# Mixer input projection as three f16 products, with mixer preparation in the expert stage and the first group's routing in the cross attention

### What does this kernel compute?

```python
# layer 0, experts, after a layer norm of the residual (2048 tokens, 32 experts, 8 chosen, 96 hidden)
logits = x @ wg.T
weights, idx = top_k(softmax(logits), 8); weights /= sum(weights)
out = sum over the chosen experts of weight * ((silu(x @ w1) * (x @ v1)) @ w2)

# layer 1, mixer (_layernorm has no weights; the mixer's own has gamma and beta)
z = _layernorm(x)
h = _layernorm(z) * gamma + beta
qkv = h @ W_in + b_in                         # 256 -> 768
# query part q; key and value parts k, v: rotary on the first 128 of 256, both divided by their norms
s = sum over the sequence of k * v
x = x + z + (0.5 * (1 + s) * q) @ W_out + b_out
```

### What was edited?

Three things are changed.

1. The statistics, norm, transposes, logits, choice and weights of the first group move from the head of the expert stage into iterations 4 to 15 of the cross attention's tile loop, with buffers held by a new class `Router`. The expert stage begins with its first chunk. Its loads change place too: the mixer's weights are loaded in the cross attention, the quantised weights after the first four `spread` chunks.
2. The folding of beta and most statistics and reciprocal deviations of the mixer move into the expert stage: statistics of group g-1 beside group g, and the beta product beside the last group.
3. In the mixer the projection has six f16 matmuls where it had two f32 ones (high x high, high x low, low x high, over two halves of the contraction). The two norm outputs are made by ACT, each in one activation from X with scale and bias; DVE makes the low half of the transposed tile.

```diff
 # layer0_cross, tensor engine, once per tile; extra_taken(t - 1) stands behind score(t + 1)
+                def extra(t):
+                    if t == WG:                      # 5
+                        ...                          # transposes of wg, 2
+                    if MZ <= t < MZ + TG:            # 6 to 9
+                        pe.wait_ge(mzready, t - MZ + 1)
+                        for c in range(C):
+                            i = nc.tensor.transpose(turn_ps[:, c * P:(c + 1) * P], mz[:, t % 2, c * P:(c + 1) * P], ident)
+                        i.then_inc(extras, 1)
+                    if t == LOGITS:                  # 10
+                        pe.wait_ge(extra_in, 1 + TG)
+                        route.find_logits(nc, turn_ps)
+                    if t == WEIGHTS:                 # 12
+                        route.turn_weights(nc, pe, turn_ps, 0, ident)
 # layer0_cross, vector engine
                 for t in range(NT):
+                    if t == LOGITS + 1:
+                        route.choose(dve, 0, turn_ps)
+                    if t == LOGITS + 2:
+                        route.weigh(dve, 0)
                     if t:
                         split_low(t - 1)
+                    if MZ <= t < MZ + TG:
+                        ...
+                        route.norm_tile(dve, mz[:, t % 2, :], Xt, 0, j).then_inc(mzready, 1)
+                    if t == LOGITS + 3:
+                        route.low_z(dve, 0)
                     ...
+                    if t == TG:
+                        route.find_stats(dve, Xt, 0)
                     norm(t)
 # layer0_experts, tensor engine
-                turn_z(0)
-                route(0)
-                turn_weights(0)
                 begin(0)
                 ...
+                        if not more and n == 4:
+                            turn_beta()
 # layer0_experts, gpsimd
                         low(it, n, n % 2)
                         ...
+                        if it and n == 8:
+                            mixer_w.first_power(pool, late_stats, it, of)
+                        if it and n == 10:
+                            mixer_w.second_power(pool, of, late_rstds)
 # layer0_experts, vector engine
-                group_stats(0)
-                norm_x(0)
-                choose(0)
-                weigh(0)
-                low_z(0)
                 hidden(0, 0)
                 ...
+                        if it and n == 5:
+                            for t in range((it - 1) * TG, it * TG):
+                                dve.bn_stats(mixer_w.st[:, t, :], Xt[:, t, :])
 # layer1_mixer, tensor engine
-                        for c in range(C):
-                            i = nc.tensor.matmul(qkv_ps[:, k % 2, a // 512, 0:n], hT[:, k % 2, c, :], win[:, c, a:a + n], start=c == 0, stop=c == C - 1)
+                    terms = [(hTs_[x], wins[y], c) for x, y in ((0, 0), (0, 1), (1, 0)) for c in range(C)]
+                        for m, (hs, ws, c) in enumerate(terms):
+                            i = nc.tensor.matmul(qkv_ps[:, k % 2, a // 512, 0:n], hs[:, k % 2, c, :], ws[:, c, a:a + n], start=m == 0, stop=m == len(terms) - 1)
 # layer1_mixer, scalar engine
+                def norm_x(it, k, first=False):
+                    ...
+                    for n, to in ((0, z), (2, h)):
+                        i = act.activation(to[:, k % 2, :], Xt[:, t, :], ACT.Identity, scale=rstd[:, n, t:t + 1], bias=rstd[:, n + 1, t:t + 1])
+                    i.then_inc(hready, 1)
+
+                for c in range(C):
+                    act.activation(wins[0][:, c, :], win[:, c, :], ACT.Copy, scale=gb[:, 0, c:c + 1]).then_inc(win_highs, 1)
+                norm_x(0, 0, True)
+                norm_x(0, 1, True)
 # layer1_mixer, vector engine
-                tile_stats(dve, Xt, st, mv, range(TG)).then_inc(stats, 1)
-                ...                                   # beta, bias, win and wout scaled
-                    dve.tensor_scalar(z[:, k % 2:k % 2 + 1, :], tile_at(Xt, t), tile_at(mv, t)[:, 0, 0:1], tile_at(rstd[:, 0, :], t), ALU.subtract, ALU.mult)
-                    dve.tensor_scalar(h[:, k % 2, :], z[:, k % 2, :], tile_at(rstd[:, 2, :], t), None, ALU.mult).then_inc(hready, 1)
+                for c in range(C):
+                    dve.wait_ge(win_highs, turns + c + 1)
+                    dve.scalar_tensor_tensor(wins[1][:, c, :], win[:, c, :], gb[:, 0, c:c + 1], wins[0][:, c, :], ALU.mult, ALU.subtract).then_inc(win_lows, 1)
+                def low_h(it, k):
+                    dve.wait_ge(hT_in, count(it, PT, k))
+                    dve.tensor_tensor(hTs_[1][:, k % 2, :, :], h_ps[:, 0:C * P].rearrange("p (c t) -> p c t", c=C), hTs_[0][:, k % 2, :, :],
+                                      ALU.subtract).then_inc(hT_low, 1)
```

More of the change, by code:

```diff
@@ L287, in place, with constants, first_power, second_power @@
         self.gb = sc.sb("m1_gb", [P, 2, C])
+        self.cst = sc.sb("m1_cst", [P, 3, NT])
+        self.st = sc.sb("m1_st", [P, NT, 6])
+        self.mv = sc.sb("m1_mv", [P, NT, 2])
+        self.rstd = sc.sb("m1_rstd", [P, 5, NT])
+    def constants(self, pool):
+        pool.memset(self.cst[:, 0, :], -0.5)
+        pool.memset(self.cst[:, 1, :], 1e-5)
+        pool.memset(self.cst[:, 2, :], -1.0)
+        pool.drain()
+    def first_power(self, pool, stats, n, some):
+        r, r2 = self.rstd[:, 0, some], self.rstd[:, 4, some]
+        pool.wait_ge(stats, n)
+        power(pool, r, self.mv[:, some, 1], self.cst[:, 1, some], self.cst[:, 0, some])
+        pool.drain()
+        pool.tensor_tensor(r2, r, r, ALU.mult)
+        pool.drain()
+        pool.tensor_tensor(r2, r2, self.mv[:, some, 1], ALU.mult)
+        pool.drain()
+    def second_power(self, pool, some, rstds):
+        r, nr, rh, nrh, r2 = (self.rstd[:, n, some] for n in range(5))
+        pool.tensor_tensor(nr, self.mv[:, some, 0], self.cst[:, 2, some], ALU.mult)
+        power(pool, rh, r2, self.cst[:, 1, some], self.cst[:, 0, some])
+        pool.drain()
+        pool.tensor_tensor(nr, nr, r, ALU.mult)
+        pool.drain()
+        pool.tensor_tensor(nrh, nr, rh, ALU.mult)
+        pool.tensor_tensor(rh, rh, r, ALU.mult).then_inc(rstds, 1)
     def load(self, nc, sp):
@@ L315, in load, with __init__, find_stats, norm_tile @@
             sp.dma_start(raw[:, n, :].rearrange("p (o n) -> p o n", o=w.shape[1]), w).then_inc(self.here, 16)
+class Router:
+    def __init__(self, nc, sc, routes_out):
+        self.wg = sc.sb("moe_wg", [E, D])
+        self.wgT = sc.sb("moe_wgT", [P, C, E])
+        self.zT = sc.sb("moe_zT", [P, C, GT])
+        self.z_high = sc.sb("moe_z_high", [P, 2, C, GT], F16)
+        self.z_low = sc.sb("moe_z_low", [P, 2, C, GT], F16)
+        self.lg = sc.sb("moe_lg", [P, TG, E])
+        self.best = sc.sb("moe_best", [P, TG, 8])
+        self.rest = sc.sb("moe_rest", [P, TG, E])
+        self.ex = sc.sb("moe_ex", [P, TG, E])
+        self.wt = sc.sb("moe_wt", [P, TG, E])
+        self.wtT = sc.sb("moe_wtT", [E, GT])
+        self.sm = sc.sb("moe_sm", [P, 2, TG])
+        self.st = sc.sb("moe_st", [P, TG, 6])
+        self.mv = sc.sb("moe_mv", [P, TG, 2])
+        self.rstd = sc.sb("moe_rstd", [P, TG])
+        self.routes = nc.dram_tensor("moe_routes", [NG, E, GT], F32).ap()
+        self.routes_out, self.routes_base = routes_out, 32
+        s = lambda n: sc.sem("moe_" + n)
+        self.weights = s("weights")
+        self.stats, self.rstds = s("stats"), s("rstds")
+        self.highs_z, self.z_split = s("highs_z"), s("z_split")
+        self.logits, self.less, self.exped, self.weighted = s("logits"), s("less"), s("exped"), s("weighted")
+        self.wt_turned, self.wt_in = s("wt_turned"), s("wt_in")
+    def find_stats(self, dve, Xt, g):
+        for j in range(TG):
+            dve.bn_stats(self.st[:, j, :], Xt[:, g * TG + j, :])
+        dve.drain()
+        for j in range(TG):
+            i = dve.bn_aggr(self.mv[:, j, :], self.st[:, j, :])
+        i.then_inc(self.stats, 1)
+    def norm_tile(self, dve, to, Xt, g, j):
+        return dve.tensor_scalar(to, Xt[:, g * TG + j, :], self.mv[:, j, 0:1], self.rstd[:, j:j + 1], ALU.subtract, ALU.mult)
+    def find_logits(self, nc, ps):
+        for j in range(TG):
+            for c in range(C):
+                i = nc.tensor.matmul(ps[:, j * E:(j + 1) * E], self.zT[:, c, j * P:(j + 1) * P], self.wgT[:, c, :], start=c == 0, stop=c == C - 1)
+        i.then_inc(self.logits, 1)
+    def choose(self, dve, g, ps):
+        lg, best, ex, rest = self.lg, self.best, self.ex, self.rest
+        dve.wait_ge(self.logits, count(g, 1, 0))
+        dve.tensor_copy(lg[:, :, :], ps[:, 0:TG * E].rearrange("p (j e) -> p j e", e=E))
+        dve.drain()
+        for j in range(TG):
+            dve.max(best[:, j, :], lg[:, j, :])
+        dve.drain()
+        dve.tensor_tensor(ex[:, :, :], lg[:, :, :], best[:, :, 0:1].broadcast_to([P, TG, E]), ALU.subtract).then_inc(self.less, 1)
+        for j in range(TG):
```

(81 more changed lines are left out.)

245 lines of the change are left out of this document (111 added, 134 removed).

### What did one profiled run look like?

One profiled execution on the slowest core, in us unless ns is written; L12 is line 12 of the kernel. 1 busy time (PEld: TensorE's weight loads), 2 busy tenths in 40 slices (PEclk: granted clock), 3 DMA queues, 4 the chain that ended last, 5 costly groups with the idle time before them and its releaser, 6 DMA issues. The chain is left out here.

```text
span 1378.2 us, 24469 instructions
## 1 busy us (share of the span) xinstructions
PE 1177.5 (85%) x9264; PEld 755.0 (55%) x9272; DVE 881.4 (64%) x1683; ACT 593.0 (43%) x1085; POOL 480.3 (35%) x450
## 2 busy tenths in 40 slices
PE   4688877899998799968999999999967968888766
PEld 2455554565664577745656656666635635555443
DVE  2788874425521466746667667666667977676795
ACT  2577764435431356632333323332312335555543
POOL 4666660022122100002233223233326663342686
PEclk9799996999999599978999999999989999998999
DMA  4113000000000122234222122222200000000000
GB/s 141 35 32 71 1 2 1 1 1 1 1 1 0 35 70 70 70 119 133 58 75 69 54 72 70 56 78 70 69 1 1 1 1 1 2 2 2 1 31 31
DMA packets 53208, 52.72 MB, mean 38 GB/s; under 512 B 26778, under 2 KB 38884, under 8 KB 53092
## 3 DMA queue, kind: packets, MB, share of 16 engines
q1 hardware_dynamic: 52344, 50.90, 12.4%
q10 hardware_dynamic: 748, 0.26, 0.1%
HBM read 48.79 MB, written 2.36 MB: 37 GB/s over the span
## 5 line engine op out<-in xcount | busy, mean ns | idle before, releaser
L1825 POOL TENSOR_TENSOR moe_h_low<-moe_hid,moe_h_high 128x512 f16<-128x512 f32 x96 | 111.8, 1164 | 283.8 <-ACT moe_h_high L1951 283.8
L1951 ACT ACTIVATE moe_h_high<-moe_hid 128x512 f16<-128x512 f32 x96 | 60.5, 630 | 240.6 <-DVE moe_hid L2031 240.6
L2027 DVE SCALAR_TENSOR_TENSOR moe_tmp<-moe_slot_ps,moe_sg 128x512 f32<-128x512 f32 x96 | 66.0, 688 | 96.5 <-ACT moe_sg L1946 48.2
L1856 PE MATMUL moe_slot_ps<-moe_z_high,w_high 128*128 128x512 f16 x384 | 115.2, 382 | 0.6 <-DVE moe_tmp L2027 0.5
L1856 PE MATMUL moe_slot_ps<-moe_z_high,w_low 128*128 128x512 f16 x384 | 114.7, 380 | 0.0
L1856 PE MATMUL moe_slot_ps<-moe_z_low,w_high 128*128 128x512 f16 x384 | 114.7, 380 | 0.0
L1865 PE MATMUL moe_out_ps<-w_high,moe_h_high 128*128 128x256 f16 x384 | 104.7, 273 | 1.0 <-POOL moe_h_low L1825 1.0
L1865 PE MATMUL moe_out_ps<-w_low,moe_h_high 128*128 128x256 f16 x384 | 104.7, 273 | 0.0
L1865 PE MATMUL moe_out_ps<-w_high,moe_h_low 128*128 128x256 f16 x384 | 104.7, 273 | 0.0
L425 POOL TENSOR_TENSOR rr<-rr,cst 128x32 f32<-128x32 f32 x16 | 87.2, 5449 | 2.6 <-issue 0.5
L2031 DVE TENSOR_TENSOR moe_hid<-moe_tmp,moe_spread 128x512 f32<-128x512 f32 x96 | 66.5, 692 | 16.0 <-issue 9.0
(11 more groups left out here) (378 smaller groups left out, 3041.1 us busy)
## 6 DMA issues: line engine op xcount, KB each, us to landing
moe_spread<-moe_routes SPq DMA_DIRECT2D x64, 192.0 KB, 2.7
moe_spread<-moe_routes SPq DMA_DIRECT2D x64, 128.0 KB, 2.8
moe_spread<-moe_routes SPq DMA_DIRECT2D x64, 64.0 KB, 2.5
x_up_raw<-in_L_ffn_w_dram SPq DMA_DIRECT2D x16, 192.0 KB, 3.0
x_up_raw<-in_L_ffn_v_dram SPq DMA_DIRECT2D x16, 192.0 KB, 3.5
x_down_raw<-in_L_ffn_w_dram SPq DMA_DIRECT2D x8, 384.0 KB, 3.3
X<-in_x_dram SPq DMA_DIRECT2D x4, 512.0 KB, 9.4
feed_raw<-in_L_attn_mem_w_dram SPq DMA_DIRECT2D x4, 512.0 KB, 6.5
```

Source lines behind the costliest of these rows:

```text
L1825: pool.tensor_tensor(h_low[:, b, :], hid[:, b, :], h_high[:, b, :], ALU.subtract).then_inc(lows, 1)
L1856: i = nc.tensor.matmul(slot_ps[:, b, x, :], ws[:, c, x, chunk_at(n)], zs[:, it % 2, c, :], start=k == 0, stop=k == 3 * C - 1)
L1951: act.activation(h_high[:, n % 2, :], hid[:, n % 2, :], ACT.Copy).then_inc(highs, 1)
L2027: dve.scalar_tensor_tensor(tmp[:, b, :], slot_ps[:, b, 1, :], H_SCALE / W_SCALE, sg[:, b, :], ALU.mult, ALU.mult).then_inc(taken, 1)
```

### How long did it take before?

| what | value |
|---|---|
| median of 3 runs | 1382.85 us (1376.93 to 1398.58) |
| profiled execution, own time | 1380.0 us |
| its span in the trace | 1378.2 us |
| PE busy | 1177.5 us (85%) |
| DVE busy | 881.4 us (64%) |
| ACT busy | 593.0 us (43%) |
| POOL busy | 480.3 us (35%) |

### What happened to the run time?

The edit saved 1.2% of the run time.

The kernel after the change takes 1370.86 us (median of 16 runs, 1363.61 to 1373.17), against 1389.24 us (median of 16, 1376.93 to 1398.58) for the kernel before on the same chips. The ratio is 0.9875, with a 95% interval of 0.9857 to 0.9893: 1.25% faster, some 17 us. The profiled execution took 1368.65 us, with a span of 1366.8 us. The kernel before had been profiled in one of its shorter executions (1380.0 us), so the two traces differ by 11.4 us only.

What follows compares the result with a forecast made beforehand. Each stretch was bound differently: a serial routing chain before the experts, PE in the experts, DVE in the steady mixer. The terms -16 + 8 - 14 + 4 - 8 = -26 us gave 1356.5 us, range 1345 to 1371 us.

Steps and rivals of the forecast that it cites:

- The first chunk should start about 16 us earlier.: Between cross attention and first expert chunk: moving the serial routing chain, which holds every engine, saves about 16 us.
- About 8 us are paid: Cross attention: moved routing costs about 4 us of PE and some 4 us more from delayed DVE softmax work.
- the 4 us: Cross attention: estimated PE time for the moved logits and transposes, 4 us.
- 4 us paid: PE-bound experts: beta product costs some 2.6 us of PE, statistics and powers perhaps 1.5 us of disturbance.
- What stays ... about 10 us. So 14 us are gained: Mixer's head, 23.7 us before: weight split, two norms, two projections and first products stay, about 10 us; 14 us gained.
- In the steady mixer ... this gives 8 us.: Steady mixer, 5.04 us a tile: a 0.42 us subtraction replaces DVE's 1.06 us norm; 8 us over some 13 tiles.
- the statistics and powers: Mixer's preparation: these go beside the experts, with perhaps 1.5 us of disturbance.
- DVE is busy through all of it: Steady mixer: DVE is busy throughout the 5.04 us tile; PE and ACT stay below 4.4 us after the change.
- The forecast of a slower kernel: Split round sets mixer tile at 6 us, cross attention loses 20 us to stalls: about 1390 us; slower by over 2%: 0.05.

### Why the prediction got the direction and overrated the gain

The main cause of the measured 17 us (ratio 0.9875) is the mixer with its preparation: with the first group's routing put back at the head of the expert stage, the ratio was still 0.9932. So the mixer and its preparation are worth about 0.7%, and the move of the routing 0.4 to 0.6% (6.0 us in the medians, 5.2 us in the traces). Within the mixer the head (from the last expert hidden tile to the first sum) became 9.5 us shorter, for 3.1 us paid in the experts, and the steady stretch 4.0 us shorter. The head's gain does not come from the f16 products: with one f32 product in their place the head was 21.6 us, for 23.6 us with them and 33.1 us before. The preparation was not put back alone, so its own share is not shown.

The forecast was -26 us, a ratio of 0.981. The places of gain and cost were named rightly, but the gain of the mixer's head, that of its steady stretch and the cost in the cross attention were each mis-sized. Between the cross attention's first tile and the mixer's end the trace shows -15.6 us.

- **"The first chunk should start about 16 us earlier."** Right: 16.0 us from the last softmax maximum of the cross attention to the first expert hidden tile.
- **"About 8 us are paid" in the cross attention.** Too little: 10.8 us. PE's own additional work was near the 4 us (logits 1.87 us, the weights' transposes 0.60 us, the others 0.4 us each or less), but DVE's statistics (1.7 us in one tile) and choice hold PE up. With the choice at the head of DVE's iteration, PE waits 1.87 us for the norm of a tile, after which the granted clock was 0.73 and 0.58 over ten microseconds; two tiles of 8.0 us became 11.4 and 11.3 us, 6.6 of the 10.8 us. With the choice moved behind the softmax work the clock stayed at 1.00 there, but the waits turned up elsewhere: the cross attention was 1.2 us shorter and the way on to the first expert hidden tile 1.6 us longer, so nothing came back. DVE was busy 73% of the time in this loop before, and at neither place tried was the choice free, since PE waits for DVE's results.
- **"4 us paid" in the experts.** Near: 3.1 us.
- **"What stays ... about 10 us. So 14 us are gained" in the mixer's head.** This step failed most, by 4.5 us: the gain was 9.5 us. From the end of the expert stage's last DVE operation to the first sum it is 17.0 us after the change, for 26.6 us before. I counted from the beta product, 2.5 us into the mixer, and took the operations left as if they followed each other without waits. In fact DVE's order had the first products behind the second tile's bias and the third tile's low half, each waiting for others, and both projections ran at the half clock for most of their time (granted clock 0.50 from 1020 to 1024 us, 0.81 from 1024 to 1028 us). With only the first products moved ahead of these two, the first sum came 3.3 us sooner and the mixer ended 3.6 us sooner.
- **"In the steady mixer ... this gives 8 us."** The sum was wrong: -4.0 us. The change left two powers of the last four tiles in POOL's loop, and each lengthened one tile to 5.7 us; without them the mixer was 2.6 us shorter. The forecast had put "the statistics and powers" wholly beside the experts, though the diff keeps the last group's in the mixer. Also, eleven tiles had taken 5.04 us, not thirteen, and the three at the end, which carry no norm, had been fast before too (3.0 to 4.4 us); they became 0.6 us longer together. The size of a tile came out right partly by luck. Forecast were 5.04 - 0.64 = 4.40 us, all of it DVE's work, and measured were 4.45 us; but DVE's own work fell to 3.93 us, and 0.52 us are a wait for POOL that the forecast did not have.
- **"DVE is busy through all of it", PE below.** Right for the kernel before, but neither half of the change would have done it alone. Three f16 products with the norms on DVE took 5.63 us a tile, worse than the 5.04 us before: DVE makes one low half more (0.33 us from start to start), and an operation of the rotary took 0.97 us beside POOL, for 0.42 us before. The norms on ACT with one f32 product took 4.84 us, set by PE. Both together took 4.45 us, and by the waits in the trace what binds then is a round through three engines: bias on DVE, squares on ACT, power on POOL, products on DVE.
- The forecast of a slower kernel, by a round of the splits at 6 us a tile and 20 us of stalls in the cross attention, did not come: the tile took 4.45 us, and the cross attention paid 10.8 us in all.
- Two figures of the forecast are slightly off. The norm on DVE ends 1.14 us after its start (1084.94 to 1086.08); the 1.06 us are the time to DVE's next operation. And 1382.85 - 26 is 1356.85 us, not 1356.5 us.

By the starts of PE's products, a tile's projection took 1.96 us as three f16 products and 2.58 us as one f32 product, a ratio of 0.76. The Trainium skill says that a true f32 product is four passes through the array (FP8 and Floating Point Precision, TensorE Precision Notes). By that page three f16 products would need three quarters of the f32 time, as an estimate, and the traces agree.

### What carries over to other kernels?

Before an engine is relieved of one operation, list the rounds of every other engine and the round trips between them: the gain ends at the next one (here 5.04, 4.84, 4.45 us), and a cheaper product on PE is worth nothing while DVE binds (with the norms on DVE the tile went from 5.04 to 5.63 us). Work moved into a loop should be priced not by its duration but by who waits for the engine behind it; here the gap it left gave 16 us, and 11 of them were paid back. And the order of the first few operations of a pipelined stage deserves its own look: one line moved gave 3.6 us, nearly as much as this change won in its whole steady stretch (4.0 us).

### What did the runs show of the hardware?

- A wait of PE of 1.87 us in the cross attention's loop was followed by a granted clock of 0.73 and 0.58 over 10 us, so partly at 1.2 GHz. The two long tiles stand in all five traces of kernels that have this wait. With the choice moved, the longest wait there was 1.69 us, and the granted clock stayed at 2.4 GHz, as it did in the changed kernel after a wait of 1.51 us at 518 us. Such a wait is not the only thing a fall follows: with the norms on DVE, where the cross attention's code is unchanged, the clock fell once more (0.56 from 600 to 605 us), PE having waited 0.65 us at most since the tile before, and one more tile took 11.33 for 8.31 us. What made it fall there is not shown.
- The kernel's last stretch, the same code in all variants, took 17.5 to 18.0 us from the last `q_val` at a granted clock of 0.81 to 0.99 (four of eight traces) and 21.5 us at 0.60 (the other four). A trace before and one after can differ by 4 us for this alone.
- DVE operations on two SBUF operands could take twice as long when POOL ran beside them: with the first products moved ahead, `m_rc` took 0.99 us beside POOL's `m_rs`, for 0.42 us in the steady stretch. There POOL lost instead: its small product `m_r`, started while DVE was at work, took 0.48 us for 0.19 us. The Trainium skill states that a DVE operation with two SBUF inputs and a GpSimd operation that reads SBUF lock each other out of a shared port pair, the one that starts first holding it (SBUF — State Buffer, SBUF: two separate sides); the rows fit that.
- POOL's power took 0.54 to 0.82 us for one column and 1.01 to 1.40 us for four, so nearly as long as or longer than a whole 128x256 addition (0.72 us).
